# Routing with the token's number inside each row instead of an inverse permutation, and the gate weights computed right after the places

## The edit

A row grows from 129 to 130 float32 words: 128 of data, the gate weight, and the token's number as an integer. The number is written into `xr` by one iota at the start and travels with the row through `sorted_x`; padding places get numbers of spare rows (N and up, four sets of 128) from the cleared rows, so that the clearing becomes four strided transfers instead of one. The stores take their target rows from the loaded tile itself. Everything that found the inverse permutation goes, with its PSUM bank. SIG moves in the list from behind SC.8 to right behind PL and SGa.

```diff
-X.21 SGa MR.0.3.2.2 MR.0.3.3.2 SC.2 OHK EX.15 EX.16 EX.17 P.18 X.22 SC.3 Sh.7 SC.4 SC.5 SC.6 MR.0.3.3.0 MR.0.3.0.1
-MR.0.3.1.3 OHP.0 MR.0.3.2.1 V.2 EX.18 SH.0.3 MR.0.3.2.3 INVA OHP.1 INV.0 INV.1 P.19 INV.2 MR.0.3.0.0 RM.0.3 SC.7 OHC
-X.23 INV.3 X.24 EX.19 EX.20 SC.8 SIG EX.21 OHP.2 OHP.3 P.20 SHa.0.3 Vf.2 OHP.4 EX.22 INV.4 P.21 X.25 Sl.5 Sl.6 P.22
...
+X.21 SGa SIG MR.0.3.2.2 MR.0.3.3.2 SC.2 EX.15 EX.16 EX.17 P.18 X.22 SC.3 Sh.7 SC.4 SC.5 SC.6 MR.0.3.3.0 MR.0.3.0.1
+MR.0.3.1.3 MR.0.3.2.1 V.2 EX.18 SH.0.3 MR.0.3.2.3 P.19 MR.0.3.0.0 RM.0.3 SC.7 X.23 X.24 EX.19 EX.20 SC.8 EX.21 P.20
...
-BANKED = ("T", "Q", "V", "W1", "M", "SH", "AFF", "CNT", "INVA")
+BANKED = ("T", "Q", "V", "W1", "M", "SH", "AFF", "CNT")
...
-    SPARE = 14
+    DUMPS = 4
+    ROW = P + 2
+    WEIGHT, TOKEN = P, P + 1
...
-        xn = sb("xn", [P, NT, P + 1])
+        xn = sb("xn", [P, NT, ROW])
-        zero = sb("zero", [P, 2 * P + 2], F16)
+        zero = sb("zero", [P, DUMPS, 2 * ROW], F16)
-        xr = sb("xr", [P, NT, 2 * P + 2], F16)
+        xr = sb("xr", [P, NT, 2 * ROW], F16)
...
                 sp.wait_ge(s_zero, 1)
-                sp.dma_start(sorted_rows.rearrange("(p r) d -> p r d", p=P),
-                             zero[:, :].bitcast(F32).unsqueeze(1).broadcast_to([P, NS, P + 1])).then_inc(s_zeroed, 16)
+                sp.wait_ge(s_dump, 1)
+                by_place = sorted_rows.rearrange("(t p) d -> p t d", p=P)
+                for k in range(DUMPS):
+                    tiles = len(range(k, NS, DUMPS))
+                    sp.dma_start(by_place[:, k:NS:DUMPS, :], zero[:, k:k + 1, :].bitcast(F32).broadcast_to([P, tiles, ROW])
+                                 ).then_inc(s_zeroed, 16)
...
-                for dst, first, step, n, per_p in ((tile_no[:], 0, 1, NS, 0), (token_tile[:], 0, 1, NT, 0),
-                                                   (partition[:], 0, 0, 1, 1), (columns, 0, 1, P, 0)):
-                    pool.iota(dst, pattern=[[step, n]], base=first, channel_multiplier=per_p,
-                              allow_small_or_imprecise_dtypes=True).then_inc(s_const, 1)
-                for first in range(0, NS, SPARE):
-                    n = min(SPARE, NS - first)
-                    pool.iota(spare[:, first:first + n], pattern=[[P, n]], base=N, channel_multiplier=1,
-                              allow_small_or_imprecise_dtypes=True).then_inc(s_spare, 1)
+                pool.iota(column(zero[:, :, 2 * TOKEN:2 * ROW].bitcast(I32)), pattern=[[P, DUMPS]], base=N,
+                          channel_multiplier=1).then_inc(s_dump, 1)
+                pool.iota(column(xr[:, :, 2 * TOKEN:2 * ROW].bitcast(I32)), pattern=[[P, NT]], base=0,
+                          channel_multiplier=1).then_inc(s_token, 1)
...
                 pool.wait_ge(s_ysb, t // FT + 1)
-                if t == 0:
-                    pool.wait_ge(s_store, 1)
-                wait(pool, s_yst[t % SPARE], 16 * (t // SPARE))
                 transfer_before()
-                pool.indirect_dma_start(out=sorted_y[:, :], out_offset=bass.IndirectOffsetOnAxis(
-                    ap=store[:, t:t + 1], axis=0), in_=xs[:, t % SLOTS, 0:P], in_offset=None).then_inc(s_yst[t % SPARE], 16)
+                tokens = xs[:, t % SLOTS, TOKEN:ROW].bitcast(U32)
+                pool.indirect_dma_start(out=sorted_y[:, :], out_offset=bass.IndirectOffsetOnAxis(ap=tokens, axis=0),
+                                        in_=xs[:, t % SLOTS, 0:P], in_offset=None).then_inc(s_yst[t % DUMPS], 16)
...
-                place_link(v.tensor_scalar(tile_of[:], posf[:], 1.0 / P, 0.5 / P - 0.5, ALU.mult, ALU.add))
...
-            def hot_tiles():
...
-            def hot_places(q):
...
-            def find_tokens():
...
-            def tokens_of_places(q):
```

More of the change, by code:

```diff
@@ L85 @@
 MR.0.3.0.3 M.0.3.3.0 P.16 QT.0.1.1 X.19 P.17 X.20 M.0.3.0.0 EX.12 EX.13 EX.14 MR.0.3.1.0 W2.7 M.0.3.2.1 PL M.0.3.2.3
-X.21 SGa MR.0.3.2.2 MR.0.3.3.2 SC.2 OHK EX.15 EX.16 EX.17 P.18 X.22 SC.3 Sh.7 SC.4 SC.5 SC.6 MR.0.3.3.0 MR.0.3.0.1
-MR.0.3.1.3 OHP.0 MR.0.3.2.1 V.2 EX.18 SH.0.3 MR.0.3.2.3 INVA OHP.1 INV.0 INV.1 P.19 INV.2 MR.0.3.0.0 RM.0.3 SC.7 OHC
-X.23 INV.3 X.24 EX.19 EX.20 SC.8 SIG EX.21 OHP.2 OHP.3 P.20 SHa.0.3 Vf.2 OHP.4 EX.22 INV.4 P.21 X.25 Sl.5 Sl.6 P.22
-OHP.5 SC.9 BLK SC.10 Vl.2 QT.0.2.0 SC.11 P.23 EX.23 QT.0.2.1 X.26 EH.24 X.27 INV.5 XL.24 REG EX.24 X.28 P.24 P.25
-SC.12 INV.6 P.26 SC.13 EH.25 PB.24 EX.25 OHP.6 INV.7 PB.25 V.3 EH.26 Sl.7 V.4 OHP.7 P.27 XL.25 SC.14 X.29 EX.26 Va.2
-SC.15 V.5 XL.26 EH.27 SC.16 FIN SC.17 SC.18 PB.26 SC.19 XL.27 EH.28 X.30 EX.27 Vl.3 SC.20 EX.28 PB.27 V.6 SC.21 Va.3
+X.21 SGa SIG MR.0.3.2.2 MR.0.3.3.2 SC.2 EX.15 EX.16 EX.17 P.18 X.22 SC.3 Sh.7 SC.4 SC.5 SC.6 MR.0.3.3.0 MR.0.3.0.1
+MR.0.3.1.3 MR.0.3.2.1 V.2 EX.18 SH.0.3 MR.0.3.2.3 P.19 MR.0.3.0.0 RM.0.3 SC.7 X.23 X.24 EX.19 EX.20 SC.8 EX.21 P.20
+SHa.0.3 Vf.2 EX.22 P.21 X.25 Sl.5 Sl.6 P.22 SC.9 BLK SC.10 Vl.2 QT.0.2.0 SC.11 P.23 EX.23 QT.0.2.1 X.26 EH.24 X.27
+XL.24 REG EX.24 X.28 P.24 P.25 SC.12 P.26 SC.13 EH.25 PB.24 EX.25 PB.25 V.3 EH.26 Sl.7 V.4 P.27 XL.25 SC.14 X.29 EX.26
+Va.2 SC.15 V.5 XL.26 EH.27 SC.16 SC.17 SC.18 PB.26 SC.19 XL.27 EH.28 X.30 EX.27 Vl.3 SC.20 EX.28 PB.27 V.6 SC.21 Va.3
 Q.4 P.28 Vl.4 XL.28 Vl.5 Vl.6 P.29 Va.4 Ql.4 Q.5 XL.29 EH.29 Va.5 Ql.5 X.31 SC.22 XL.30 SC.23 PB.28 MR.1.0.1.0 Vl.7
@@ L158, in build @@
     LOW_BY_TENSOR = 4
-    N_CONST = N_EARLY + 10
+    N_CONST = N_EARLY + 6
     SLOTS = 32
@@ L164, in build @@
     SENT = 4
-    SPARE = 14
+    DUMPS = 4
     APART = 3
     KF = 6
-    PLACES_BY_ACT = (1, 3, 5, 7)
-    PLACES_BY_DVE = tuple(q for q in range(8) if q not in PLACES_BY_ACT)
+    ROW = P + 2
+    WEIGHT, TOKEN = P, P + 1
     Y_FIRST = (6, 7)
@@ L256, in build @@
         posf = sb("posf", [P, NT])
[L257 to L265, removed]
         pos = sb("pos", [P, NT], U32)
-        store = sb("store", [P, NS], U32)
         slot = sb("slot", [1, NS, E])
@@ L279, in build @@
         inv_den = sb("inv_den", [P, GT])
-        xr = sb("xr", [P, NT, 2 * P + 2], F16)
+        xr = sb("xr", [P, NT, 2 * ROW], F16)
         h_hi = sb("h_hi", [P, HB, FC * P], F16)
         h_lo = sb("h_lo", [P, HB, FC * P], F16)
-        hot_p = h_lo[:, 0:2, :].rearrange("p u (t d) -> p u t d", t=GT)
-        columns = h_lo[:, 2, 0:P]
-        far = h_hi[:, 0, :].rearrange("p (t d) -> p t d", t=GT)
         psum = ctx.enter_context(nc.psum_tensor("psum", [P, 8, 512], F32))
@@ L301, in build @@
         s_zero = sem("s_zero")
+        s_dump = sem("s_dump")
+        s_token = sem("s_token")
         s_c1p = sem("s_c1p")
@@ L355, in build @@
         s_placed = sem("s_placed")
-        s_pos = sem("s_pos")
         s_blocks = sem("s_blocks")
@@ L360, in build @@
         s_alpha = sem("s_alpha")
[L361 to L366, removed]
         s_index = sem("s_index")
@@ L369, in build @@
         s_sent = [sem(f"s_sent{i}") for i in range(SENT)]
-        s_store = sem("s_store")
         s_mm = sem("s_mm")
@@ L392, in build @@
         s_ysb = sem("s_ysb")
-        s_yst = [sem(f"s_yst{i}") for i in range(SPARE)]
+        s_yst = [sem(f"s_yst{i}") for i in range(DUMPS)]
         s_yin = [sem(f"s_yin{g}") for g in range(NG)]
@@ L396, in build @@
         s_weight = sem("s_weight")
-        s_hota = sem("s_hota")
-        s_far = sem("s_far")
         s_out = sem("s_out")
@@ L434, in freed @@
                 return s_placed, 1
-            if kind == "INVA":
-                return s_store, 1
             if kind == "W1":
@@ L460, in sums @@
             return (5, 6) if late >= 0 and late % 2 == 0 else (3, 4)
-        sorted_rows = bass.AP(sorted_x.bitcast(F32).tensor, 0, [[P + 1, NS * P], [1, P + 1]])
-        sorted_halves = bass.AP(sorted_x.tensor, 0, [[2 * P + 2, NS * P], [1, 2 * P]])
+        sorted_rows = bass.AP(sorted_x.bitcast(F32).tensor, 0, [[ROW, NS * P], [1, ROW]])
+        sorted_halves = bass.AP(sorted_x.tensor, 0, [[2 * ROW, NS * P], [1, 2 * P]])
         token_ys = sorted_y[0:N, :].rearrange("(t p) d -> p t d", p=P)
@@ L540, in load_rows @@
                 for t in range(max(0, first - SLOTS), end - SLOTS):
-                    sp.wait_ge(s_yst[t % SPARE], 16 * (t // SPARE + 1))
+                    sp.wait_ge(s_yst[t % DUMPS], 16 * (t // DUMPS + 1))
                 at = first % SLOTS
@@ L575, in _ @@
                 load_rows(pairs)
-            for u in range(SPARE):
-                sp.wait_ge(s_yst[u], 16 * len(range(u, NS, SPARE)))
+            for u in range(DUMPS):
+                sp.wait_ge(s_yst[u], 16 * len(range(u, NS, DUMPS)))
             for g in LAST_ROWS:
@@ L615, in _ @@
             pool.wait_ge(s_zero, 1)
-            pool.affine_select(out=minus16[:], in_=zero[:, 0:P], compare_op=ALU.not_equal, fill=-W_SCALE, base=0,
+            pool.affine_select(out=minus16[:], in_=zero[:, 0, 0:P], compare_op=ALU.not_equal, fill=-W_SCALE, base=0,
                                pattern=row, channel_multiplier=-1).then_inc(s_const, 1)
@@ L620, in _ @@
```

(68 more changed lines are left out.)

## The computation

```python
def attention(x, qk, ov):
    scores = einsum('bsd,de,bte->bst', x, qk, x) / sqrt(128)       # causal
    return einsum('bst,btd,de->bse', softmax(scores), x, ov)

def expert_layer(x, centroids, ln_g, ln_b, w1, b1, w2, b2):        # 8 experts, F = 512
    aff = x @ centroids.T
    eid = argmax(aff, axis=-1)                                     # one expert for each token
    alpha = sigmoid(sum(x * centroids[eid], axis=-1, keepdims=True))
    xln = layernorm(x) * ln_g[eid] + ln_b[eid]
    ffn = relu(xln @ w1[eid] + b1[eid]) @ w2[eid] + b2[eid]
    return x + alpha * ffn

xn = layernorm(x)
out = x + attention(xn, qk, ov) + expert_layer(xn, ...)
```

## Where the time went without the edit

| what | value |
|---|---|
| time, median of 3 runs | 230.17 us (229.49 to 231.74) |
| profiled execution: its time, its span | 229.06 us, 227.3 us |
| busy: PE, DVE, ACT, POOL | 94%, 79%, 70%, 50% of the span |
| chain that ended last, by engine | PE 53%, DMA 17%, DVE 12%, issue 9%, POOL 4% |
| in it: DMA sorted_x<-xr,pos | 12% |
| PE busy from 70 to 80, 80 to 90, 90 to 120, 120 to 130 us | 10.00, 9.51, 30.00, 9.08 us |
| PE idle before L1498 (first matmuls of a hidden tile) | 0.8 us in all, 0.6 of it until DMA v_full<-sorted_x |
| DMA sorted_x<-zero (the clearing), issue to landing | 22.6 us |

### One profiled run, no edit

The page is one execution under the profiler, slowest core; times in us unless marked ns, Lnnn a source line. Parts: engine busy times, 40 slices in busy tenths (PEclk is TensorE's granted clock), DMA queues, the critical chain, the costliest instruction groups (busy, mean ns, idle before and its releaser), DMA issues.

```text
span 227.3 us, 6920 instructions
## 1 busy us (share of the span) xinstructions
PE 214.1 (94%) x2471; PEld 166.9 (73%) x2471; DVE 179.5 (79%) x467; ACT 158.4 (70%) x354; POOL 113.3 (50%) x158
## 2 busy tenths in 40 slices
PE   8669979989999999999999899999999999999994
PEld 5434445768778868767766789899898997787773
DVE  5798999999989699899999795656466543467974
ACT  4888989947538889876656655455555548788691
POOL 8465488994000187877767013565677764500000
PEclk9988999988999999999999999999999999999999
DMA  6994141399920011111111494555565111167435
GB/s 175 306 244 100 50 143 38 90 175 132 129 29 0 0 39 60 38 58 49 47 51 48 76 210 119 137 142 129 131 153 118 49 49 38 35 171 202 142 90 145
DMA packets 41297, 23.50 MB, mean 103 GB/s; under 512 B 12424, under 2 KB 39088, under 8 KB 41264
## 3 DMA queue, kind: packets, MB, share of 16 engines
q1 hardware_dynamic: 38656, 18.24, 37.1%
q0 software_dynamic: 2272, 4.67, 6.3%
q10 hardware_dynamic: 336, 0.14, 0.2%
HBM read 11.15 MB, written 9.34 MB: 90 GB/s over the span
## 4 chain that ended last, share of the span: by engine, by line
PE 53%; DMA 17%; DVE 12%; issue 9%; POOL 4%; ACT 2%; SPq 2%; POOLq 0%; DVEq 0%
DMA sorted_x<-xr,pos 12%; PE psum L1498 4%; PE psum L1526 4%; PE psum L1525 4%; PE psum L1524 4%; PE psum L1499 4%; PE psum L1500 4%; PE psum L1396 3%; PE psum L1362 3%; PE psum L1363 3%; PE psum L1364 3%; POOL sorted_x L685 3%; PE psum L1339 3%; PE psum L1413 3%; DMA x_sb<-in_L_attn_input_data 3%
## 5 line engine op out<-in xcount | busy, mean ns | idle before, releaser
L695 POOL DMA_INDIRECT sorted_y<-xn,store x39 | 37.8, 969 | 36.0 <-ACT xn L1229 22.1
L685 POOL DMA_INDIRECT sorted_x<-xr,pos x32 | 32.5, 1014 | 34.7 <-issue 28.5
L1090 ACT ACTIVATE p_sb<-psum 128x512 f32<-128x512 f32 (+1 forms) x80 | 42.0, 533 | 9.7 <-PE psum L1396 7.6
L944 DVE TENSOR_TENSOR p_lo<-p_sb,p_hi 128x512 f16<-128x512 f32 (+3 forms) x56 | 35.3, 638 | 11.1 <-ACT p_sb L1090 10.8
L1058 DVE SCALAR_TENSOR_TENSOR h_lo<-psum,h_hi 128x512 f16<-128x512 f32 x39 | 26.5, 689 | 21.2 <-ACT h_hi L1221 21.1
L1084 ACT ACTIVATE p_hi<-psum 128x512 f16<-128x512 f32 (+3 forms) x56 | 30.3, 543 | 17.0 <-PE psum L1413 13.2
L1221 ACT ACTIVATE h_hi<-psum 128x512 f16<-128x512 f32 x39 | 23.1, 598 | 21.6 <-PE psum L1500 21.1
L929 DVE TENSOR_REDUCE row_max<-psum 128x1 f32<-128x512 f32 x48 | 31.6, 683 | 2.2 <-PE psum L1339 2.1
L1498 PE MATMUL psum<-v_full,w_hl 128*128 128x128 f16 x156 | 28.1, 219 | 0.8 <-DMA v_full<-sorted_x 0.6
L1526 PE MATMUL psum<-w_hl,h_lo 128*128 x156 | 28.1, 219 | 0.0
L1525 PE MATMUL psum<-w_hl,h_hi 128*128 x156 | 28.1, 219 | 0.0
(11 more groups left out here) (208 smaller groups left out, 552.4 us busy)
## 6 DMA issues: line engine op xcount, KB each, us to landing
w_raw<-in_L_ffn_w SPq DMA_DIRECT2D x16, 256.0 KB, 3.4
sorted_x<-zero SPq DMA_DIRECT2D x1, 2515.5 KB, 22.6
xn<-sorted_x SPq DMA_DIRECT2D x8, 258.0 KB, 4.2
x_sb<-in_L_attn_input_data SPq DMA_DIRECT2D x8, 256.0 KB, 6.2
xn<-sorted_y SPq DMA_DIRECT2D x8, 256.0 KB, 6.8
out<-x_sb SPq DMA_DIRECT2D x6, 256.0 KB, 2.4
sorted_y<-xn,store POOLq DMA_INDIRECT x39, 2.3
sorted_x<-xr,pos POOLq DMA_INDIRECT x32, 2.4
```

The lines of the kernel that those rows point to most:

```text
L685: pool.indirect_dma_start(out=sorted_rows, out_offset=bass.IndirectOffsetOnAxis(ap=pos[:, i:i + 1], axis=0), in_=xr[:, i, :].bitcast(F32), ...
L695: pool.indirect_dma_start(out=sorted_y[:, :], out_offset=bass.IndirectOffsetOnAxis(ap=store[:, t:t + 1], axis=0), in_=xs[:, t % SLOTS, 0:P ...
L944: v.tensor_tensor(p_lo[:, u, off:GW], p_sb[:, u, off:GW], p_hi[:, u, off:GW], ALU.subtract).then_inc(s_plo, 1)
L1090: a.activation(p_sb[:, u, off:GW], bank[SCORE[n % R]][:, off:GW], ACT.Exp, scale=SCALE).then_inc(s_exp, 1)
```

## On the chip

The edit saved 1.9% of the run time.

| | before | after |
|---|---|---|
| median of 10 runs each | 230.39 us (229.08 to 232.32) | 226.25 us (225.18 to 227.03) |
| ratio, 95% interval | | 0.9808 (0.9773 to 0.9844) |
| profiled execution: time, span | 229.06, 227.3 us | 227.75, 226.0 us |
| busy: PE, DVE, ACT, POOL | 214.1, 179.5, 158.4, 113.3 us | 212.6, 170.9, 149.9, 114.0 us |
| chain: PE, DVE, DMA | 53%, 12%, 17% | 68%, 19%, 3% |

The account below looks back on a forecast made before the run. PE and the chain of sends were taken as level at the first expert matmul: 230.2 - 2.9 (matmuls) - 0.5 (idle before them) - 0.6 (wait for rows) - 0.2 (vector work, bank) = 226.0 us, range 224.2 to 228.3 us.

Parts of the forecast that it names:

- The chain of sends and PE are level at the first expert matmul, so shortening either alone brings almost nothing: At about 129.6 us PE waits only 0.6 us for the turned rows; the change shortens both paths.
- The first send goes 8 to 9 us earlier, and at the pace of before the rows are turned at about 120 us: Chain of sends: sigmoids right behind the places; last rows landed and turned at about 120 us instead of 129.
- The 32 matmuls are worth 2.9 us of PE: The inverse permutation's matmuls on PE go, 2.9 us, and 0.5 us of idle before them.
- DVE and ACT lose their work on the one-hot tiles; this buys only a few tenths: DVE loses 4.6 us of one-hot places, ACT 5.1 us; PE hardly waited for either; 0.2 us in the sum.
- The sum, 4.2 us: Whole kernel: 230.2 - 2.9 - 0.5 - 0.6 - 0.2 = 226.0 us.
- After 130 us the work is PE's and untouched, so the gain lasts: After 130 us the chain is PE's; PE, about 4.0 us earlier, should keep that gain to the end.
- DVE may stand still at the early sigmoids: Could give part back: DVE waits at the moved sigmoids until ACT has come to its exponential; no size given.
- The clearing takes twice as long: Strongest way to slower: four strided transfers take twice 22.6 us, first send at about 87 us, total about 238 us.
- The rotation of PSUM banks shifts: Could give part back: the bank rotation shifts by one job for all that follows; no size given.

## Review

### Why the prediction was right

Forecast were 226.0 us and faster; measured were 226.25 us, 4.1 us less. The main cause: the change took work off PE and off the vector engines together, and started the sends 8.7 us earlier, in the one stretch where the three paths were level, from the counts to the first expert matmul. In the profiles this stretch fell from 66.0 to 63.3 us. No part alone brings the gain. With the earlier sends alone the kernel took 229.01 us (ratio to the kernel before 0.9974), with the work removed but the sends late 233.0 us (1.0118, six executions from 228.39 to 235.49 us), with all of it 226.25 us (0.9808).

- *The chain of sends and PE are level at the first expert matmul, so shortening either alone brings almost nothing.* Right, and the strongest step; the two runs above show both halves, the first less sharply (0.3% by the ratio, but 1.5 us by the medians of 229.01 and 230.5 us). The 0.6 us that PE waited for the turned rows in the trace of before is one execution, though. In the kernels with early sends the timed runs lie close (standard deviations of 0.7 to 0.9 us in six kernels), in those with late sends wide (1.7 us over 29 runs of the kernel before, 2.6 over the 6 with the work removed and the sends late). PE's clock does not make this spread: at a granted clock of 0.983 to 0.985, 16 runs of the kernel before took 227.63 to 232.56 us, and the four such runs with only the sends earlier 228.37 to 229.03 us. The spread fits sends whose lateness differs from run to run and reaches the end only where they are the last path; none of the high runs was traced, so this is inferred.
- *The first send goes 8 to 9 us earlier, and at the pace of before the rows are turned at about 120 us.* The start was right (69.7 us for 78.4), the pace was not: the last send came only 5.1 us earlier. Turning was only issued at 120.7 us and, with the 5.8 us that one such transfer took to land, done by 126.5 us; PE came at 128.1. So the chain had slack, as forecast, but by this estimate as little as 1.6 us, where the forecast times left 5 to 6.
- *The 32 matmuls are worth 2.9 us of PE.* This term was mis-sized. 2.9 us is the union of busy times, in which each group of four counts with a tail of 0.17 us, under which the next matmul already runs. In PE's order four of them move the next matmul by 0.21 us, so 32 take 1.7 us (the kernel before):

```profile
85.04 0.38 PE L1310 MATMUL psum<-hot_k,h_lo 128*128 128x117 f16 x4
85.25 0.38 PE L1362 MATMUL psum<-qT_hi,kT_hi 128*128 128x512 f16 x1
```

  Taking 31 of them away beside the earlier sends shortened the stretch by 1.5 us in the profiles and the time by 0.6 us (229.01 to 228.38 us). The Trainium skill warns of the same measure for another use (Perfetto Trace Analysis, "Identifying the Most-Contended Engine": matmul occupancy is not a good measure of how close a kernel is to roofline, because pipelined instructions look smaller in the trace). As a price for a few matmuls the busy time erred the other way here, 2.9 us for 1.7 us of order.
- *DVE and ACT lose their work on the one-hot tiles; this buys only a few tenths.* Alone that holds: without that work the time stayed at 228.92 us beside 229.01. Beside the removed matmuls it fails: then it is worth 2.2 us (228.38 to 226.15 us), or 1.5 us of the stretch in the profiles. DVE is full from 100 to 120 us (9.85 and 9.86 us of 10 after the change), and PE stands still for it there (0.6 us after the change); only a DVE that also comes sooner lets PE keep the gain. That it is DVE's work and not ACT's is read from the traces (ACT is busy for 6.3 and 6.2 us of 10 there); the two were not taken away apart. The kernels of this and the step before do not bring the rows back to token order; they do the same transfers.
- *The sum, 4.2 us.* Its terms were 0.6 us for the wait for the rows, 3.4 for the matmuls and the idle time before them, and 0.2 for the vector work. Taken away in that order the parts measured 1.5, 0.6 and 2.2 us by the medians. That the total came out within 0.3 us is luck.
- *After 130 us the work is PE's and untouched, so the gain lasts.* Right: 97.7 us from the first expert matmul to the end before, 97.9 after.
- *DVE may stand still at the early sigmoids.* It did not; the weights were ready 0.7 us behind the places. *The clearing takes twice as long.* Its four transfers, issued by 47.8 us, took 12 to 14 us each instead of one of 22.6, and the DMA engines were idle (share 0.04) from 60 to 70 us; it held nothing. *The rotation of PSUM banks shifts.* That it cost anything no run shows.

Open: how much of the gain is the PSUM bank's. With the bank held again, and nothing computed in it, the changed kernel took 227.42 us, 1.2 us more, but the intervals overlap and the profile shows 0.2 us; and with the bank still held in the kernel before, but the sends early and the matmuls and the vector work gone, the time was 226.15 us. The wider row and the six short operations of DVE (1.3 us of busy time) were not tried by themselves; that last kernel had both as before, so little is left for them.

Open, too: the profiles account for 2.7 of the 4.1 us. The spread above may be a part of the rest, and PE's clock another: over the whole run it was 0.989 to 1.000 in the timed executions of the changed kernel, and 0.983 on the mean of 29 later ones of the kernel before (those of the ten compared here are not known). In the kernel with early sends and without the vector work the time rose by 1.0 us for each 0.01 of clock, so up to about 1 us of the 4.1 could be the clock's, by that estimate. It is not the main cause: with early sends and both kinds of work gone the ratio was 0.9831 at equal mean clocks (0.983 and 0.984).

### What to carry to other kernels

Where a trace shows a wait of half a microsecond at a meeting of two paths, take both as binding, and ask which third engine is full a little further on: cuts on one path were worth little here, and cuts on all of them more than their sum. Price a matmul by how far it moves the next one in the engine's order, not by its busy time. Put what starts a long chain of dependent transfers (here three short vector operations) as early as its inputs allow; the room also takes up late landings.

### What the runs showed of the hardware

A vector operation beside an elementwise one of GpSimd can take much longer. In the kernel with early sends and without the one-hot work a DVE operation of 39 elements a partition took 1.77 us, its neighbours 0.20; POOL ran a TENSOR_TENSOR in that time. First DVE, then POOL (timelines):

```profile
86.70 0.20 DVE L890 TENSOR_TENSOR spare_f<-psum,spare 128x39 f32<-128x39 f32 x1
86.94 1.77 DVE L892 TENSOR_TENSOR spare_f<-spare,spare_f 128x39 f32<-128x39 f32 x1
88.74 0.20 DVE L894 TENSOR_TENSOR spare_f<-spare_f,token_f 128x39 f32<-128x39 f32 x1
```

```profile
86.52 0.96 POOL L685 DMA_INDIRECT sorted_x<-xr,pos  x1 [0.30 <-DMA sorted_x<-xr,pos]
87.50 1.13 POOL L745 TENSOR_TENSOR v_lo<-v_full,v_hi 128x512 f16<-128x512 f32 x1
```

In the kernel before, a `p_lo` subtraction at 120.09 us took 1.94 us beside POOL's TENSOR_TENSOR of 120.31 (1.16 us), against 0.68 us elsewhere. In seven of the eight profiles POOL's `w_hl` operation between 112 and 121 us falls on such a `p_lo` of DVE, in the stretch where DVE is full. With only the sends earlier this stood ahead of PE's longest wait there (1.1 us), and in the changed kernel it is the 0.99 us in the chain that ended last. To place that operation elsewhere was not tried.

The operations that stretched read two tiles from SBUF, or are single-input ones that write f16 or integers from SBUF (the four one-hot compares at 79.12 us: 2.30 us instead of 0.74; in the changed kernel with late sends a `neg_max` of 128x4 elements: 0.77 us instead of 0.18). Those that read PSUM kept their time: `v_lo<-psum,v_hi` took 0.69 us at 94.32 us beside POOL's TENSOR_TENSOR of 93.81. The Trainium skill states such a sharing (GPSIMD Engine Reference, section 1, "Specifications": the SBUF interfaces are shared with VectorE, with contention for DVE instructions that have two SBUF inputs or run in a 2-port mode). The traces agree for the operations with two SBUF inputs; whether the others ran in such a mode they do not show. They add a size, up to about 1.6 us for each POOL operation that meets one.
